# Eight mixing turns written out in one free order per engine, with two products of a turn rearranged

**Trace summary.** One profiled execution on the slowest core, in us unless ns is written; L12 is line 12 of the kernel. 1 busy time (PEld: TensorE's weight loads), 2 busy tenths in 40 slices (PEclk: granted clock), 3 DMA queues, 4 the chain that ended last, 5 costly groups with the idle time before them and its releaser, 6 DMA issues.

```text
span 1729.7 us, 37121 instructions
## 1 busy us (share of the span) xinstructions
PE 1568.5 (91%) x15408; PEld 1324.8 (77%) x15408; DVE 1001.2 (58%) x1701; ACT 752.7 (44%) x1359; POOL 357.6 (21%) x360
## 2 busy tenths in 40 slices
PE   6778989989898855999999999988999899999898
PEld 4556667667676634899988999978999899998797
DVE  2657888778787443555453444566554434455663
ACT  3245576575665643333333333453333333334522
POOL 2422524425234013011011011101110111040000
PEclk9989999999999866999999999999999999999999
DMA  6000000000000101000000000000000020000000
GB/s 194 7 7 1 14 14 2 13 13 0 6 0 7 47 1 61 2 32 2 32 32 32 2 32 32 32 1 32 32 2 32 32 80 2 32 2 2 1 25 25
DMA packets 25965, 39.56 MB, mean 23 GB/s; under 512 B 11648, under 2 KB 20704, under 8 KB 23264
## 3 DMA queue, kind: packets, MB, share of 16 engines
q1 hardware_dynamic: 25824, 37.46, 6.6%
HBM read 35.36 MB, written 2.10 MB: 22 GB/s over the span
## 4 chain that ended last, share of the span: by engine, by line
PE 55%; DVE 3%; ACT 1%; issue 1%; DVEq 1%
PE ps L1311 33%; PE ps L1352 10%; PE ps L1337 4%; PE ps L1420 4%; PE ps L1452 2%; PE ps L1326 1%; DVE h_lo L1607 1%; PE ps L1319 1%; DVE h_hi L1605 1%; DVE xn L1598 0%; ACT xn L1497 0%; DVEq L1606 0%; DVE v L1643 0%; DVE xres L1626 0%; DVE st L1585 0%
## 5 line engine op out<-in xcount | busy, mean ns | idle before, releaser
L1626 DVE TENSOR_TENSOR xres<-ps,xres 128x1024 f32<-128x1024 f32 x64 | 78.4, 1225 | 275.8 <-PE ps L1352 275.8
L1509 ACT ACTIVATE c_hi<-ps,hb 128x512 fp32r<-128x512 f32 x128 | 80.9, 683 | 267.9 <-PE ps L1337 267.9
L1284 POOL CAST w_hi<-early 128x2048 fp32r<-128x2048 f32 x15 | 28.5, 1897 | 738.1 <-PE ps L1352 732.1
L1311 PE MATMUL ps<-w_hi,ctx_hi 128*128 128x256 f32 x512 | 149.4, 292 | 1.3 <-ACT k3T L1527 1.3
L1352 PE MATMUL ps<-w_hi,c_hi 128*128 128x256 f32 x512 | 144.7, 283 | 6.3 <-DVE c_lo L1617 6.3
L1352 PE MATMUL ps<-w_hi,c_lo 128*128 128x256 f32 x512 | 144.2, 282 | 0.0
L1311 PE MATMUL ps<-w_lo,ctx_hi 128*128 128x256 f32 x512 | 144.1, 281 | 0.0
L1352 PE MATMUL ps<-w_lo,c_hi 128*128 128x256 f32 x512 | 144.0, 281 | 0.0
L1311 PE MATMUL ps<-w_hi,ctx_lo 128*128 128x256 f32 x512 | 144.0, 281 | 0.0
L1643 DVE TENSOR_TENSOR v<-ps,vb 128x512 f32<-128x512 f32 x128 | 87.8, 690 | 95.3 <-PE ps L1311 83.3
L1311 PE MATMUL ps<-h_hi,w_hi 128*128 128x512 f32 x256 | 110.2, 431 | 31.7 <-DVE h_lo L1607 15.1
(11 more groups left out here) (246 smaller groups left out, 3995.2 us busy)
## 6 DMA issues: line engine op xcount, KB each, us to landing
early<-in_w SPq DMA_DIRECT2D x16, 1024.0 KB, 4.9
early<-in_vrows SPq DMA_DIRECT2D x16, 256.0 KB, 5.1
cin<-in_ctx SPq DMA_DIRECT2D x8, 256.0 KB, 3.1
wsq<-in_sq SPq DMA_DIRECT2D x1, 2048.0 KB, 8.2
cinb<-in_ctx SPq DMA_DIRECT2D x8, 256.0 KB, 2.7
xn<-in_fc SPq DMA_DIRECT2D x2, 1024.0 KB, 9.2
out<-xres SPq DMA_DIRECT2D x4, 512.0 KB, 2.9
xres<-in_x SPq DMA_DIRECT2D x1, 1792.0 KB, 9.5
```

What stands on the lines that cost most here:

```text
L1311: last = pe.matmul(out, a, b, start=n == 0, stop=n == len(every) - 1)
L1509: act.activation(c_hi[:, hd].rearrange("p (a x) -> p a x", a=2), ps[:, BC:BC + 2, hd * GT // 2:(hd + 1) * GT // 2], ACT.Identity, bias=hb[ ...
L1626: ve.tensor_tensor(xres[:, tiles(g), :], ps[:, BO:BO + 2, :].rearrange("p a (b x) -> p (a b) x", x=E), xres[:, tiles(g), :], ALU.add).then ...
```

**Old kernel.**

- time, median of 3 runs: 1727.86 us (1727.47 to 1728.64)
- the profiled execution: time, span: 1731.78 us, 1729.7 us
- TensorE busy in the span: 1568.5 us (91%)
- VectorE: 1001.2 us (58%)
- ScalarE: 752.7 us (44%)
- GpSimd: 357.6 us (21%)
- mean granted clock of TensorE: 0.96 of full speed

**Reference program.**

```python
# L0: att = what the 8-step state read-out collects, plus the bonus
c   = att - mean_over_head(att)
y   = (c * rsqrt(mean_over_head(c**2) + 1e-5) * gn_w + gn_b) * silu(g)
x1  = x + y @ Wo.T
# L2: a = softmax(...), content from x, style from ctx
ml  = Wl @ ctx + bl
x4  = x3 + (Wo @ (ml @ a.T) + bo)
```

**Change tried.**

1. `weave` no longer goes by iterations. The eight turns of a part follow one another, and each engine has one string of steps over all eight turns, with no hardware loop; the step strings are new.
2. Group norm: the constant product that gave the mean is made into `eye - mean` once, so that one product gives the centred values. ScalarE squares them and scales them by `gn_w` from PSUM; VectorE's subtraction and ScalarE's affine pass go, and `gn_b` is added in the product with the gate.
3. L2: `Wo @ Wl` and `Wo @ bl + bo` are made once, in turn 0. The product with `Wo` (`out 2`) and the eviction ahead of it (`moT`) go.
4. `widen_heads`, `read_widened` and `make_heads` move from behind iteration 0 into steps of part `a` of turn 0.

```diff
 TAKE = {
-    "tensor": "rarrcracrrbbrrbararabrrcrraabrrrabraarbcraacrabcarbcbbrbrrbb",
-    "scalar": "rccaacbbaababcbbbcarrarbcrbacarbrcrbabaarrbb",
-    "vector": "rrrcararbrbrrrarrcrraarrrrcaacrrabrbrcbrbrbrrbrcbar",
-    "gpsimd": "rrrrrrrrrrrrarrrrabaacacaa",
+    "tensor": [
+        "aaaaaaaaaaaaarrarrrrrrarrrrarrararrararaararaabraarrrrabarrrbrrabrrarraarrbrrbrarrarbraaraarbaarbbbr",
...
+        "rarcrrcrrbbrrcrrbrrbbrrbrcrcrbrcbrbbbrbbcrrrcbbbbbcbbccbcbbbbbccbcccc",
...
+    "vector": [
+        "aaaaaaaarrrrrarrarrarrrrrarrbrraaarabrarrrrrrrarrararrrarrrrarrarrbarrbaarbbrbrrbrbrrrrracrararbrab",
...
+        centre = blk[:, 1, :]
+        blo = sb("blo", [P, 1])
+        wl, wlo = xnb[:, 0, 0:P], w2l[:, 2, :]
-        moT = xnb
...
-        def weave(eng, name, parts, after_first=None):
-            def iteration(n):
-                running = {p: parts[p](n - behind if behind else n) for p, behind in BEHIND.items()
-                           if p in parts and (not isinstance(n, int) or 0 <= n - behind < TURNS)}
...
-            with eng.Fori(DEPTH + 1, TURNS) as n:
-                iteration(n)
+        def weave(name, parts):
+            def turns(part):
+                for g in range(TURNS):
+                    yield from part(g)
+            running = {p: turns(part) for p, part in parts.items()}
+            for steps in running.values():
+                next(steps)
+            for p in "".join(TAKE[name]):
+                next(running[p], None)
...
+            def fold_values():
+                pe.wait_ge(fold_read, 1)
+                mm(ps[:, C1, 0:P], wl, w2l[:, 3, :])
+                mm(ps[:, C1, P:P + 1], w2l[:, 3, :], col[:, BL0:BL0 + 1]).then_inc(folded, 1)
...
-                yield "mean"
+                yield "cen"
                 pe.wait_ge(VR.sem, VR.at(g, "att"))
                 for c in HALVES:
-                    last = mm(chan(R0)[:, c, :], blk[:, 1, :], att[:, c, :])
+                    last = mm(chan(R0)[:, c, :], centre, att[:, c, :])
...
-                yield "end"
-                pe.wait_ge(AC.sem, AC.at(g, "moT"))
-                for j in range(MJ):
-                    last = mm(tok(C1)[:, j, :], w2l[:, 3, :], moT[:, j, :])
-                last.then_inc(PC.sem, PC.one("out 2"))
...
                 yield "sq"
-                act.wait_ge(VR.sem, VR.at(g, "cen"))
-                act.activation(sq, cen, ACT.Square).then_inc(AR.sem, AR.one("sq"))
+                act.wait_ge(PR.sem, PR.at(g, "cen"))
+                act.activation(sq, chan(R0), ACT.Square).then_inc(AR.sem, AR.one("sq"))
+                yield "cen"
+                for c in HALVES:
+                    last = act.activation(cen[:, c, :], chan(R0)[:, c, :], ACT.Copy, scale=vec("gn_w", c))
+                last.then_inc(AR.sem, AR.one("cen"))
...
-                yield "affine"
-                act.wait_ge(VR.sem, VR.at(g, "scaled"))
-                for c in HALVES:
-                    last = act.activation(att[:, c, :], zr[:, c, :], ACT.Identity, bias=vec("gn_b", c), scale=vec("gn_w", c))
-                last.then_inc(AR.sem, AR.one("affine"))
...
-                yield "moT"
-                act.wait_ge(PC.sem, PC.at(g, "mo"))
-                act.activation(moT[:], tok(C0), ACT.Identity, bias=col[:, BL0:BL0 + 1]).then_inc(AC.sem, AC.one("moT"))
...
-                yield "cen"
-                ve.drain()
-                ve.wait_ge(PR.sem, PR.at(g, "mean"))
-                ve.tensor_tensor(cen, att[:], chan(R0), ALU.subtract).then_inc(VR.sem, VR.one("cen"))
...
-                yield "scaled"
-                ve.drain()
+                yield "y"
                 ve.wait_ge(PR.sem, PR.at(g, "wide"))
-                ve.tensor_tensor(zr[:], cen, chan(R0), ALU.mult).then_inc(VR.sem, VR.one("scaled"))
-                yield "y"
-                ve.drain()
-                ve.wait_ge(AR.sem, AR.at(g, "affine"))
-                ve.tensor_tensor(zr[:], att[:], gT[:], ALU.mult).then_inc(VR.sem, VR.one("y"))
+                ve.wait_ge(AR.sem, AR.at(g, "cen"))
+                ve.tensor_tensor(zr[:], cen, chan(R1), ALU.mult)
+                ve.drain()
+                for c in HALVES:
+                    last = ve.scalar_tensor_tensor(zr[:, c, :], zr[:, c, :], vec("gn_b", c), gT[:, c, :], ALU.add, ALU.mult)
+                last.then_inc(VR.sem, VR.one("y"))
...
-                ve.wait_ge(PC.sem, PC.at(g, "out 2"))
-                ve.scalar_tensor_tensor(slot(g), tok(C1), col[:, BO0:BO0 + 1], x3[:], ALU.add, ALU.add)\
+                ve.wait_ge(PC.sem, PC.at(g, "mo"))
+                ve.scalar_tensor_tensor(slot(g), tok(C0), blo[:], x3[:], ALU.add, ALU.add)\
```

More of the change, by code:

```diff
@@ L56 @@
 TAKE = {
-    "tensor": "rarrcracrrbbrrbararabrrcrraabrrrabraarbcraacrabcarbcbbrbrrbb",
-    "scalar": "rccaacbbaababcbbbcarrarbcrbacarbrcrbabaarrbb",
-    "vector": "rrrcararbrbrrrarrcrraarrrrcaacrrabrbrcbrbrbrrbrcbar",
-    "gpsimd": "rrrrrrrrrrrrarrrrabaacacaa",
-}
-BEHIND = {"a": 0, "r": 1, "b": 2, "c": 3}
-DEPTH = max(BEHIND.values())
+    "tensor": [
+        "aaaaaaaaaaaaarrarrrrrrarrrrarrararrararaararaabraarrrrabarrrbrrabrrarraarrbrrbrarrarbraaraarbaarbbbr",
+        "brrbrarbarrcrracrrabbrrabrarcbrrrarabarbrarbaarcarbaarcbcbbrbrrbbracrrarcrrbbarrbrrcarraarbrbarrrbrb",
+        "arcraarcaacbrababbrbrrbbrraarrcrcrararabrbrcbarrbrrbaarbrabcrarcarabrcbrbbabrabbrrrrcracrrabbrrbrrbr",
+        "raraarbarrcrarrbaarbcraaracraabrbcbbrbrrrbrbrrcarrarrcarraarbrcbbrrabbaabrrrbacrracabrcbrabbrbbarrrb",
+        "rarcrrcrrbbrrcrrbrrbrrbbrrbrcrcrbrcbrbbbrbbcrrrcbbbbbcbbccbcbbbbbccbcccc",
+    ],
+    "scalar": [
+        "aaaaaaaaaaaaaaraaabrrrrbarraraarrraabaaabaabbabrrrrababarrbrababrrcarabbcacaaabbabcbbbcbrrarrabcabar",
+        "rbrcbabaarrcbcbarcaaabbbacbbbcbrrrracbabcrarbarbaabararabrcaacbbcabcbbcbbbbcaarrbrrcbabbrrarcaaarrbc",
+        "brbacababbaabcbbcarrrbracaacbrrbrbbaarrcabcrbaaaacbabcbbbcbbacrbrbrrcbaabrrbraabarrcbcbcbcabbbbcbbrc",
+        "rrbrcrbbbrrrbcccbrbrbbbbcbbccbbcbbbccbccbccc",
+    ],
+    "vector": [
+        "aaaaaaaarrrrrarrarrrarrrrrarrbrraaarabrarrrrrrrarrararrrarrrrarrarrbarrbaarbbrbrrbrbrrrrracrararbrab",
+        "rrrrcararrcrracraacrbbbrbrbrrbrcabarcrrrarrbrbarcrrrrrraarrcrrcaarrbbracbrbrbrbrcaabarrrrcrrbrrarrbc",
+        "arrrarcrrcarraabrbbcrbbrbrcrrbrcaabrrrrarbrrrrrarrrcrararrraaccrrbacbrbbrbrrbrcbrrrrcrarararrbrarrbc",
+        "rrarcrarracaacbbrrbbbrbrcrrrbrrcrrrbrrbrcrrrrrrarrcrrccbbrrbbbrbrcrrbcrbbrcccbbcbbbbcbcccccc",
+    ],
+    "gpsimd": [
+        "aaaaaraarrrrrrrrrrrrrrraaaararaabrrrrrrrrrrrrrraaaraaaarrrrrrrrrrrarrraarbacraaacrrrrrrrrrrrrarrrrba",
+        "cacraaaarrrrrrrrarrrbrraacracrraaabrrrrrrrrrrarrrraaacraacarrrrrrrrrrrararbarrcacaraarrrrrrrrrrrrrrb",
+        "rccbcccc",
+    ],
+}
 SQ = ["Wr", "Wk", "Wv", "Wg", "Wo", "fWk", "fWr", "fWv", "aWq", "aWk", "aWv", "aWo"]
@@ L252, in mixers @@
             sem(n) for n in ("constants_ready", "spread_ready", "heads_made", "widen_made", "widen_read"))
+        folded, fold_read = sem("values_folded"), sem("fold_read")
         w3_in = sem("layer3_weights_loaded")
@@ L263, in mixers @@
         PR = Steps(sem("tensor_r_steps"), ["spread 0"] + [x for d in D[1:] for x in (f"spread {d}", f"collect {d - 1}")]
-                   + ["bonus", f"collect {S - 1}", "mean", "var", "wide", "out", "x1", "ffn k", "ffn r", "ffn v"])
-        AR = Steps(sem("scalar_r_steps"), ["row", "sq", "gn sd", "blocks", "affine", "sd 1", "xn 1", "xs 1", "kk", "ffn tanh"])
+                   + ["bonus", f"collect {S - 1}", "cen", "var", "wide", "out", "x1", "ffn k", "ffn r", "ffn v"])
+        AR = Steps(sem("scalar_r_steps"), ["row", "sq", "cen", "gn sd", "blocks", "sd 1", "xn 1", "xs 1", "kk", "ffn tanh"])
         VR = Steps(sem("vector_r_steps"), ["ruk"] + [x for d in D for x in (f"kv {d}", f"scan {d}")]
-                   + ["bonus v", "att", "cen", "gn rs", "scaled", "y", "mv 1", "rs 1", "xr", "x2"])
+                   + ["bonus v", "att", "gn rs", "y", "mv 1", "rs 1", "xr", "x2"])
         GR = Steps(sem("gpsimd_r_steps"), ["first 0"] + [x for d in D for x in ([f"first {d + 1}"] if d + 1 < S else []) + [f"read {d}"]])
@@ L272, in mixers @@
         GB_ = Steps(sem("gpsimd_b_steps"), ["mask"])
-        PC = Steps(sem("tensor_c_steps"), ["mn", "s2 0", "s2 1", "p2 0", "p2 1", "mo", "out 2"])
-        AC = Steps(sem("scalar_c_steps"), ["sd", "xn 2", "mnT", "exp2 0", "exp2 1", "p2T 0", "p2T 1", "moT"])
+        PC = Steps(sem("tensor_c_steps"), ["mn", "s2 0", "s2 1", "p2 0", "p2 1", "mo"])
+        AC = Steps(sem("scalar_c_steps"), ["sd", "xn 2", "mnT", "exp2 0", "exp2 1", "p2T 0", "p2T 1"])
         VC = Steps(sem("vector_c_steps"), ["rs 2", "neg2 0", "neg2 1", "sum2 0", "sum2 1", "x4"])
@@ L278, in mixers @@
         block = stack.enter_context(nc.Block())
-        def weave(eng, name, parts, after_first=None):
-            def iteration(n):
-                running = {p: parts[p](n - behind if behind else n) for p, behind in BEHIND.items()
```

(92 more changed lines are left out.)

**Estimate beforehand.** TensorE was taken to set the mixing stage's pace where turns overlap. Filled holes of 11 us in the loop and 15 in the fill, 13 in the drain and 10 of removed work made 49 us, so 1679 us, range 1648 to 1708.

**Outcome.** Faster: a run takes 2.7% less time than it did.

The kernel after takes 1683.34 us (median of 4 runs, 1680.5 to 1684.59); the ratio to the kernel before is 0.9731, 95% interval [0.9707, 0.9755]. The profiled execution took 1680.5 us, its span is 1678.7 us.

What follows compares the result with a forecast made beforehand.

Steps and rivals of the forecast that it cites:

- refilled holes: Mixing stage: next turn's products fill TensorE's idle time, half of 22 us in looped turns, a third of the fill's 47.5.
- removed work: Mixing turns: one TensorE product, its eviction and waits go; 1.3 us a turn, about 10 us in eight.
- shorter end of the drain: Drain: direct path from last mixing product to residual sum, 2.9 us, plus 2 us off the group norm chain.
- the prediction ended its fill: Start of the mixing stage: the first 237 us, where turns fill the pipeline, with TensorE idle 47.5 us.
- shorter group norm: Group norm chain: centring subtraction and affine pass go, an estimated 2 us, counted once, in the drain.
- chain that runs alone: Drain: last turn's group norm, feed-forward and two attentions still run alone, so 13 of 43.4 us idle are taken.
- written-out code: Risk: instruction fetches, with fixed lists losing 3 us a turn, give about 1750 us; slower had chance 0.07.
- 22 us of idle time in the looped turns: Four looped turns: TensorE busy 260.9 of 283 us; half the idle time, 11 us, to be filled.

**Why the prediction was right in its total and wrong in some of its terms.**

**The main cause.** The free order of the steps made the kernel faster. With the turns written out and both product changes in, but the steps in the old order, the ratio to the kernel before was 0.9918; with the new order 0.9731. That is 32 of some 46 us. In the profiles of these two kernels the order gives 13 us in the fill (to the point where turn 2's values are ready for its recurrence), 9 in the five turns between, 13 in the drain (from turn 7's values to the last residual sum of the stage). The prediction put 34 us on refilled holes (15 in the fill, 11 in the loop, 8 in the drain), 10 on removed work and 5 on a shorter end of the drain, 49 in all, for 1679 us; 1683.3 was measured. Cut one turn later, nearer to where the prediction ended its fill, the order gives 14.6 us in the fill and 7.5 in the four turns behind it. No run gave the middle turns the new order alone.

**Refilled holes are only half of it.** The prediction took the whole gain of the order from TensorE's idle time. With the turns written out and both product changes in, the old order left TensorE 107.0 us idle and 540.5 busy up to the stage's end, the new order 87.7 idle and 524.7 busy, with 3707 product instructions in the trace of either. So some 19 of the 35 us in these profiles are filled holes, and 16 are the same products taking less time. The granted clock rose with it, from 0.91 to 0.97 between the values of turns 0 and 2, from 0.97 to 1.00 in the five turns, from 0.80 to 0.86 in the drain (only ahead of turn 0's values it fell, from 1.00 to 0.90). The prediction had no term for that.

**Fill: right in size, and a gain that stays.** The prediction gave the fill 15 us. With both product changes and the turns written out, the new order in the first three iterations alone took the kernel from 0.9918 to 0.9844, about 13 us. TensorE takes part `r` (recurrence, group norm, feed-forward) turn by turn, and a turn's recurrence writes the PSUM bank of the feed-forward ahead of it, so in the fill the length of part `r` sets the pace. Most of the gain comes early: from turn 0's values (`v_lo`) to its group norm's wide product (`blocks,widen`) the old order took 41.5 us and the new one 33.4. In the old order steps of other parts stand ahead of the recurrence, and its first read-out product (`work,sel`) comes at 43.21, 7.8 us behind `v_lo` at 35.4:

```profile
35.63 1.99 PE L349 MATMUL ps<-early,wsq 128*128 128x256 f32 x8
37.28 0.58 PE L349 MATMUL ps<-v_hi,spread 128*128 128x512 f32 x1
...
43.21 2.08 PE L349 MATMUL ps<-work,sel 128*128 128x256 f32 x4 [2.00 <-POOL work L1129]
```

in the kernel after it is 4.6 us behind `v_lo` at 33.6:

```profile
33.85 0.50 PE L363 MATMUL ps<-v_hi,spread 128*128 128x512 f32 x1
...
38.16 1.13 PE L363 MATMUL ps<-work,sel 128*128 128x256 f32 x4 [0.29 <-POOL work L1141]
```

With the old order the rest of turn 0's `r` (group norm's wide product, feed-forward) and the first product of turn 1's recurrence stood like this:

```profile
76.87 2.07 PE L349 MATMUL ps<-blocks,widen 128*128 128x256 f32 x4 [2.63 <-ACT blocks L758]
78.73 4.34 PE L349 MATMUL ps<-early,wsq 128*128 128x256 f32 x16
...
93.41 3.78 PE L349 MATMUL ps<-work,wsq 128*128 128x256 f32 x8 [3.60 <-DVE work L890]
96.99 3.75 PE L349 MATMUL ps<-wsq,work 128*128 128x256 f32 x16
100.39 0.58 PE L349 MATMUL ps<-v_hi,spread 128*128 128x512 f32 x1
```

and in the kernel after:

```profile
67.04 1.13 PE L363 MATMUL ps<-blocks,widen 128*128 128x256 f32 x4 [0.37 <-ACT blocks L773]
...
81.66 3.37 PE L363 MATMUL ps<-work,wsq 128*128 128x256 f32 x8 [1.53 <-DVE work L904]
84.83 3.97 PE L363 MATMUL ps<-wsq,work 128*128 128x256 f32 x16
88.44 0.59 PE L363 MATMUL ps<-v_hi,spread 128*128 128x512 f32 x1
```

This part is 2.1 us shorter. Turn 1's values lay ready at 83.8 and waited until 100.4; after the change they are ready at 80.4 and wait until 88.4.

**Drain: 17 us where 13 were predicted, for the most part by another mechanism.** The prediction counted 2.9 us for the product and eviction that no longer stand at the end, 2 us for a shorter group norm, and 8 for filled holes. The profile shows 17.1 us. The direct end is there (the residual sum starts right behind the last mixing product): from the gated attention's sum `x3` to the style attention's `x4` the kernel before took 34.1 us, and 31.2 with the two product changes alone, the 2.9 that were predicted. But from `v_lo` of turn 7 to `x2`, the sum behind its feed-forward, where the group norm lies, the kernel before took 80.5 us and the kernel after 81.1: nothing came off there. From `x2` to `x3` it took 43.7 and 32.4 us, and turn 6's style attention no longer stands on TensorE between turn 7's feed-forward and its next transposes. Giving only the steps behind that feed-forward the new order brought 4 us, all of them behind `x3`: from `x2` to `x3` it still took 44.7. So these 11 to 12 us need the new order earlier, and the trace points at turn 6's part starting beside the feed-forward; no run moved that part alone. What the prediction held for a chain that runs alone was a queue with another turn's waiting step in front.

**Removed work: mis-sized.** The step that TensorE's removed product saves 1.3 us a turn, about 10 us in eight, with 2.9 us more at the end, measured 7 us when the two product changes were made in the old order with the loop (0.9959). With the turns written out, the five middle turns took 341.5 us with the old products and 343.6 with the new ones: none of the saved TensorE time arrived there. The trace shows one difference. In each of these turns TensorE waits some 2.1 us for GpSimd ahead of the first read-out product. Written out with the old products, that product then took 1.10 us in all five turns:

```profile
243.34 1.10 PE L348 MATMUL ps<-work,sel 128*128 128x256 f32 x4 [2.08 <-POOL kv L1093]
```

with the new products and the same order 1.73 us in one turn and 2.05 in four, at the lower of the two clock levels, 1.2 GHz (granted clock 0.83 in the 10 us around the line shown):

```profile
240.68 2.05 PE L349 MATMUL ps<-work,sel 128*128 128x256 f32 x4 [2.08 <-POOL kv L1104]
```

The granted clock of the five turns was 1.00 with the old products and 0.97 with the new ones, and TensorE's busy time 313.7 and 314.9 us in spite of the removed products. The products alone do not decide it: in the kernel before, with the old products, the product behind this wait took 1.10 to 1.13 us in three of the five turns and some 2.07 in two; and with the new products and the new order in the fill only, 1.10 in two turns, 2.04 in two, 1.35 in one. In the kernel after the wait is 0.6 to 1.6 us, the product took 1.10 us in all five turns, the granted clock is 1.00 and the busy time 310.5. Why the same wait ends in a lower clock in one turn and not in another, no run here settles, nor whether the clock or a chain of waits kept the written-out turns at about 68 us with either set of products. The page "TensorE: Matmul & The Clock Gate" of the Trainium skill, section "Loop structure matters more than you think", says that the loop nest decides whether matmuls stay at the full clock; these traces agree in part, as with the same products the order of steps alone went with 0.97 or 1.00, but one order of steps also gave both, with different products.

**The group norm: no gain to be seen.** The 2 us taken for its shorter chain do not show: with `Wo` folded and nothing else changed the ratio was 0.9959 [0.9934, 0.9983], with fold and group norm together 0.9959 [0.9940, 0.9977]. From turn 7's values to `x2` these took 81.9 and 80.7 us, the kernel before 80.5.

**The loop: left out of the sum.** The prediction spoke of written-out code only as a risk, for its instruction fetches. Writing the turns out and changing nothing else gave 0.9951, about 8 us. The four looped turns took 280.6 us and the same written out 273.2; 5.3 of these 7.4 us are TensorE's busy time, at a granted clock of 0.95 to 1.00 in the loop and 1.00 written out. This term was missing, and the removed work with the shorter end was put at 15 us where both product changes together gave 7. The two errors nearly cancelled, so that the total came within 5 us is in part luck.

**The middle turns: near in the sum, by other terms.** Half of the 22 us of idle time in the looped turns plus five turns' share of removed work is some 17 us; the stretch of five turns got 14.2 us shorter. Step by step, though, writing the turns out gave 7.3 us, the product changes cost 2.1, and the order gave 9.0, of which 4.7 were idle time of TensorE and 4.3 its busy time. TensorE is now busy 93% of the stretch, 310.5 of 334.6 us.

**What to carry to other kernels.**

Where several engines take steps of overlapping turns from fixed lists, look for steps that stand ready behind a waiting step of another turn, above all in fill and drain, where one string for every iteration fits worst; a head start in the fill stayed to the end here. Work taken off the busiest engine need not shorten the stretch: here five turns lost products of TensorE and not a microsecond, at a lower granted clock. When a new order pays, look whether idle time fell or busy time; here it was half and half. Undo the order, the products and the loop one at a time before crediting any of them.

**What the runs showed of the hardware.**

Four turns of the same instructions ran at a granted clock of 0.95 to 1.00 in the hardware loop and at 1.00 throughout when written out (68.2 to 68.5 us a turn instead of 68.9 to 71.4). A wait of TensorE of 2.1 us was followed by the same product at full clock (1.10 us) in some turns and at half clock (2.05 us) in others, also among the turns of one kernel. The same 3707 product instructions kept TensorE busy 540.5 us in one order of steps and 524.7 in another.
